# Multi-head attention on 8 cores: V buffers cleared later, stores after moves, moves split 7 and 9, V weights rounded on VectorE

## The chip, the cores and the metric

The kernel runs on the 8 cores of one Trainium2 chip, each core on its own eighth of the batch, with no talk between them. The metric is the device time in microseconds of the slowest core. The profile shows one execution; the times are those of separate runs.

## What is computed

```python
def _L0_rec_ref(x, W_Q, W_K, W_V, W_res):      # x: (512, 64, 128), 8 heads of 32
    Q = jnp.einsum('bnd,hdk->bhnk', x, W_Q)
    K = jnp.einsum('bnd,hdk->bhnk', x, W_K)
    V = jnp.einsum('bnd,hdk->bhnk', x, W_V)
    scores = jnp.einsum('bhnk,bhmk->bhnm', Q, K) * SCALE
    attn = jax.nn.softmax(scores, axis=-1)
    ctx = jnp.einsum('bhnm,bhmk->bhnk', attn, V)
    ctx = ctx.transpose(0, 2, 1, 3).reshape(x.shape[0], x.shape[1], H * ATT)
    res = x @ W_res
    return jax.nn.relu(ctx + res)
```

## The kernel before

Each core has 4096 tokens, 16 pairs of tiles of 128 tokens; LAST is pair 15. x comes in transposed (128 features on the partitions). Every projection is made of three products of rounded parts: w_lo x_hi, w_hi x_lo, w_hi x_hi, where the hi part is the number rounded to fp32r and the lo part is the rest. So x and the weights (K, Q, and V with the residual, 256, 256 and 512 columns) have to be rounded and subtracted before PE can use them.

All work is queued by hand. Each engine has its own list; a function step(s) issues its share of step s, and semaphores tie the lists together.

- TensorE (PE) in step s: attend(s - 5), then the scores of pair s in two halves (line 360), a projection of keys or queries of a later group of two pairs (line 304, project_group), and project_vr(s - 1), V and residual of the pair before. project_group_keys(1) waits until the rest x_lo of pairs 1 to 3 is there. The last two steps are written out: in step 15 first_scores(15), attend(10), project_vr(15), attend(11), second_scores(15), transpose(14); in step 16 attend(12), transpose(15), attend(13), attend(14), attend(15). keep_busy(n) issues n products of zeros that nobody reads.
- VectorE (DVE): maximum over the scores (line 603), subtraction (shift, 612 and 618), 32x32 transposes (turn, 627), the scaling of the context by the inverse sum (632, 638), and the rounding of x from pair 4 on (round_x, line 671). At the start it rounds and splits the weights of K and Q (586, 588).
- ScalarE (ACT): copies of keys, queries and V out of PSUM (478 to 515), exp (524, 530), the last ReLU (finish, 539), the rounding of x of pairs 0 to 3 (497).
- GpSimd (POOL): zeros in the four v_blocks buffers (set_zeros, 236), ones in their last columns (set_ones, 241 to 243), x_lo (rest_x, 252), rounding and splitting of the weights of V and residual (split_vr_weights, 258, 259), context plus residual (add_residual, 269).
- Moves: in pairs 0 to 13 the exponentials are put into place for attend by 16 DMA copies for every two pairs (line 188), half of them issued by SyncE (SP_BLOCKS), half by POOL (POOL_BLOCKS). Pairs 14 and 15 are turned by PE instead (transpose).
- Stores (line 198): SP issues a store of each pair after its ReLU; the last tile's store is issued by ScalarE (578). In step s SP issues the moves and then the stores of the pairs whose context is formed in step s.

The buffers rotate: v_blocks 4, res_sb 5, context_sb 4, probs_t 3, out_sb 3. The weights and x arrive in eight loads: two of weights, x of pair 1, x of pairs 2 and 3, then the weights of V and residual (line 214), then the rest of x. The x of pair 0 is loaded by ScalarE.

Of the kernel before, what the change touches and what calls it, by code (L numbers as in the profile page):

```python
# [7 lines left out]
def build_attention_program(nc: bass.Bass, x_t: bass.AP, w_t: bass.AP, out: bass.AP):  # L8
# [36 lines left out]

    WIDE = {LAST - 1, LAST}
    V_RING, R_RING, C_RING, P_RING, O_RING = 4, 5, 4, 3, 3
    SP_BLOCKS, POOL_BLOCKS = range(8), range(8, QB * QB)
    X_LOADS = [(0, PAIR), (PAIR, 2 * PAIR), (2 * PAIR, 4 * PAIR), (4 * PAIR, 8 * PAIR), (8 * PAIR, TOKENS)]

    ctx = ExitStack()
    with ctx:
# [139 lines left out]
        @block.sync  # L192
        def _(sp):
            def store(first, tiles, done, count):
                i, u = first // GT % O_RING, first % GT
                rows = out[first * TILE:(first + tiles) * TILE, :].rearrange("(t p) f -> p t f", p=TILE)
                sp.wait_ge(done, count)
                sp.dma_start(rows, out_sb[i][:, u:u + tiles, :]).then_inc(stored[i], 16)

            def step(s):  # L200
                if s % 2 == 0 and s - 1 in DMA_PAIRS:
                    sp.wait_ge(exped, s)
                    move_blocks(sp, (s - 1) // 2, SP_BLOCKS, moved)
                for q in CTX_PAIRS.get(s, []):
                    if q < LAST:
                        store(2 * q, 2, finished, q + 1)

            sp.dma_start(w_in[:, 0:F], w_t[:, 0:F]).then_inc(w_loaded[0], 16)
            sp.dma_start(w_in[:, F:2 * F], w_t[:, F:2 * F]).then_inc(w_loaded[1], 16)
            for i in range(1, len(X_LOADS)):  # L210
                a, b = X_LOADS[i]
                sp.dma_start(x_in[:, a:b], x_t[:, a:b]).then_inc(x_loaded[i], 16)
                if i == 2:
                    sp.dma_start(w_in[:, 2 * F:], w_t[:, 2 * F:]).then_inc(w_loaded[2], 16)
            for s in range(STEPS):
                step(s)
            store(TILES - 2, 1, last_finished, 1)

            groups = TILES // GT
            for i in range(O_RING):  # L220
                stores = 2 * len(range(i, groups, O_RING)) + (1 if (groups - 1) % O_RING == i else 0)
                sp.wait_ge(stored[i], 16 * stores)

        @block.gpsimd
        def _(pool):
# [8 lines left out]
            def set_zeros(buffers):  # L234
                for v in buffers:
                    in_turn(nc.gpsimd.memset(v[:, :, :, :, :, :], 0.0))
# [17 lines left out]

            def split_vr_weights():
                cols = slice(2 * F, 4 * F)
                pool.wait_ge(w_loaded[2], 16)
                in_turn(nc.gpsimd.tensor_copy(w_hi[:, cols], w_in[:, cols]))
                nc.gpsimd.tensor_tensor(w_lo[:, cols], w_in[:, cols], w_hi[:, cols].bitcast(fp32),
                                        ALU.subtract).then_inc(vr_weights_split, 1)  # L260

# [10 lines left out]
            def step(s):  # L272
# [8 lines left out]
                if s + 5 < PAIRS:  # L281
                    rest_x(s + 5)


            set_zeros(v_blocks[:2])
            rest_x(1)
            rest_x(2)
            rest_x(3)
            split_vr_weights()
            set_zeros(v_blocks[2:])  # L290
            set_ones()
            for s in range(STEPS):
                step(s)

# [1 line left out]
        def _(pe):  # L296
# [139 lines left out]
            def step(s):  # L436
# [21 lines left out]
                    transpose(LAST - 1)  # L458
                else:
                    attend(LAST - 3)  # L460
                    transpose(LAST)
                    for q in (LAST - 2, LAST - 1, LAST):
                        attend(q)

            pe.wait_ge(zeros_set, 1)
            keep_busy(8)
            project_keys(0)
            keep_busy(2)
            project_queries(0)
# [5 lines left out]
        def _(act):  # L475
# [60 lines left out]
            def finish(q):  # L536
                o = out_sb[q // 2 % O_RING][:, q % 2 * 2:q % 2 * 2 + 2, :]
                act.wait_ge(added, q + 1)
                nc.scalar.activation(o, o, ACT.Relu).then_inc(finished, 1)  # L539

            def step(s):
                if s >= 2:
                    copy_vr(s - 2)
# [17 lines left out]
            a, b = X_LOADS[0]  # L561
            act.dma_start(x_in[:, a:b], x_t[:, a:b]).then_inc(x_loaded[0], 16)
            round_x(0)
            copy_queries(0)
            round_x(1)
            round_x(2)
            round_x(3)
            copy_keys(1)
# [5 lines left out]
            exp_turned_by_pe(LAST)  # L574
            for q in (LAST - 4, LAST - 3, LAST - 2, LAST - 1):
                finish(q)
            act.wait_ge(last_finished, 2)
            act.dma_start(out[(TILES - 1) * TILE:, :],
                          out_sb[LAST // 2 % O_RING][:, GT - 1, :]).then_inc(stored[LAST // 2 % O_RING], 16)
# [2 lines left out]
        def _(dve):  # L582
            def split_w(part):
# [3 lines left out]
                dve.wait_ge(w_rounded, part + 1)  # L587
                nc.vector.tensor_tensor(w_lo[:, cols], w_in[:, cols], w_hi[:, cols].bitcast(fp32),  # L588
                                        ALU.subtract).then_inc(w_split, 1)

            def first_rest_x():
                dve.wait_ge(x_rounded, 1)
# [68 lines left out]
                nc.vector.tensor_tensor(out_sb[g % O_RING][:, 2 + u, :], vr_psum(LAST)[:, u, F:2 * F],  # L661
                                        context_sb[LAST % C_RING][:, u, :], ALU.add).then_inc(last_added, 1)

            def finish_last(u):
                o = out_sb[LAST // 2 % O_RING][:, 2 + u, :]
                dve.wait_ge(last_added, u + 1)
                nc.vector.tensor_scalar(o, o, 0.0, None, ALU.max).then_inc(last_finished, 1)

            def round_x(q):
                dve.wait_ge(x_loaded[x_load_of(q)], 16)  # L670
                nc.vector.tensor_copy(x_hi[:, columns(q)], x_in[:, columns(q)]).then_inc(more_x_rounded, 1)  # L671
# [19 lines left out]
            first_rest_x()  # L691
            split_w(1)
            copy_first_keys()
            for s in range(PAIRS):
                step(s)
            for q in (LAST - 3, LAST - 2, LAST - 1):
                context(q)
            for u in range(2):
                invert_last(u)
                scale_last(u)  # L700
                add_last(u)
                finish_last(u)


# [24 lines left out]
```

## Time and profile before

| what | value |
|---|---|
| times of two runs, median | 107.09 and 107.35, 107.22 us |
| profiled execution, its own time | 106.62 us |
| its span on the slowest core (core 0) | 104.8 us (cores 103.7 to 104.8) |
| busy, share of the span: PE, DVE, ACT, POOL | 89%, 76%, 72%, 62% |
| instructions: PE matmuls, DVE, ACT, POOL | 2219, 103, 134, 106 |
| DMA traffic | 14.48 MB, mean 138 GB/s |

The profile is of one execution, on its slowest core where no other is named. The span goes from the first to the last instruction; the execution's own time has 1.8 us more around it. Starts are in us from the start of the core's span. Matmuls are pipelined and their ends are modelled. A group of instructions names line, engine, operation, and what is written from what. PEld is PE's loading of stationary operands, which runs beside the matmuls.

### The profile page before, as it was taken

The page shows a single profiled execution, that of the slowest core. Times are in us where ns is not written, and L with a number is a line of the kernel's source. Part 1 is how long each engine was busy: PE and PEld are TensorE (multiplying, and loading weights), DVE is VectorE, ACT ScalarE, POOL GpSimd, SP SyncE. Part 2 cuts the span into 40 slices and gives each one's busy share as a digit, 9 for nine tenths or more (in the row PEclk, how much of TensorE's full clock was granted, in tenths as well). Part 3 has the DMA queues.
Part 4 walks back from the last instruction along what each step waited for, and adds up shares of the span by engine and source line. Part 5 has one row for each costly group of instructions (what it writes and reads, how often), then busy time and mean ns, then how long its engine had stood idle before and what let it go on. Part 6 is the DMA issues. An engine that isn't in the chain of part 4 may idle for free.

```text
span 104.8 us, 4995 instructions; the slowest of 8 cores (103.7 to 104.8 us)
## 1 busy us (share of the span) xinstructions
PE 93.1 (89%) x2219; PEld 72.5 (69%) x2219; DVE 79.9 (76%) x103; ACT 75.7 (72%) x134; POOL 65.0 (62%) x106
## 2 busy tenths in 40 slices
PE   5999998999999999999999999999999999986400
PEld 2367775877878777878787877878787877765300
DVE  1444999989897979897989898988888823962950
ACT  4123568889989597979797988888888869964220
POOL 7006988497269669935994399609940896422900
PEclk9999999999999999999999999999999999999996
DMA  1799200057027405834384329441854085534363
GB/s 50 196 290 357 105 9 0 6 152 233 22 61 228 117 6 147 239 98 132 106 262 125 117 69 284 143 128 30 277 159 148 6 271 173 163 105 136 72 219 84
DMA packets 10021, 14.48 MB, mean 138 GB/s; under 512 B 2192, under 2 KB 6800, under 8 KB 9872
## 3 DMA queue, kind: packets, MB, share of 16 engines
q1 hardware_dynamic: 7920, 10.23, 30.9%
q0 software_dynamic: 1792, 3.67, 12.7%
q8 instruction: 17, 0.28, 1.3%
q10 hardware_dynamic: 288, 0.26, 1.0%
q14 instruction: 4, 0.03, 0.3%
HBM read 2.62 MB, written 4.19 MB: 65 GB/s over the span
## 4 chain that ended last, share of the span: by engine, by line
PE 76%; DVE 14%; DMA 3%; issue 3%; ACT 1%
PE kq_banks L304 21%; PE score_banks L360 19%; PE vr_banks L304 19%; PE ctx_banks L426 13%; DVE row_max L603 3%; DMA w_in<-w_t 3%; DVE shifted L612 2%; DVE x_hi L671 2%; PE kq_banks L426 1%; DVE turned L627 1%; DVE shifted L618 1%; PE score_banks L403 1%; PE score_banks L426 1%; DVE out_sb L661 1%; DVE context_sb L651 1%
## 5 line engine op out<-in xcount | busy, mean ns | idle before, releaser
L188 POOL DMA_DIRECT2D probs_t<-probs x56 | 27.8, 503 | 2.5 <-ACT probs L524 2.5
L269 POOL TENSOR_TENSOR out_sb<-res_sb,context_sb 128x512 f32<-128x512 f32 x15 | 19.3, 1287 | 15.5 <-DVE context_sb L638 15.5
L511 ACT ACTIVATE v_blocks<-vr_banks 64x256 f32<-64x256 f32 x60 | 23.0, 384 | 5.2 <-PE vr_banks L304 4.7
L603 DVE TENSOR_REDUCE row_max<-score_banks 128x16 f32<-128x1024 f32 x16 | 19.6, 1223 | 7.9 <-PE score_banks L360 7.9
L360 PE MATMUL score_banks<-kT,qT 32*64 32x64 f32 x1024 | 22.2, 223 | 2.0 <-DVE shifted L612 0.4
L360 PEld LDWEIGHTS score_banks<-kT,qT 32*64 32x64 f32 x1024 | 17.9, 132 | 7.4 <-PE score_banks L360 3.4
L252 POOL TENSOR_TENSOR x_lo<-x_in,x_hi 128x256 fp32r<-128x256 f32 x15 | 10.9, 733 | 15.3 <-DVE x_hi L671 9.2
L627 DVE STREAM_TRANSPOSE turned<-shifted 128x1024 f32<-128x1024 f32 x14 | 17.4, 1246 | 0.5
L612 DVE TENSOR_TENSOR shifted<-score_banks,row_max 128x1024 f32<-128x1024 f32 x14 | 17.1, 1224 | 0.5
L426 PEld LDWEIGHTS ctx_banks<-v_blocks,probs_t 128*32 128x32 f32 (+1 forms) x864 | 13.7, 111 | 4.5 <-issue 3.9
L426 PE MATMUL ctx_banks<-v_blocks,probs_t 128*32 128x66 f32 (+1 forms) x864 | 15.9, 222 | 0.2 <-ACT v_blocks L511 0.2
L524 ACT ACTIVATE probs<-turned 128x1024 f32<-128x1024 f32 x14 | 14.7, 1052 | 0.0
L304 PE MATMUL kq_banks<-x_hi,w_lo 128*128 128x512 f32 (+1 forms) x32 | 13.8, 431 | 0.2 <-DVE w_lo L588 0.2
L304 PE MATMUL kq_banks<-x_lo,w_hi 128*128 128x512 f32 (+1 forms) x32 | 12.3, 384 | 0.0
L304 PE MATMUL kq_banks<-x_hi,w_hi 128*128 128x512 f32 (+1 forms) x32 | 12.1, 378 | 0.0
L304 PE MATMUL vr_banks<-w_lo,x_hi 128*128 128x512 f32 x30 | 11.9, 397 | 0.0
L539 ACT ACTIVATE out_sb<-out_sb 128x512 f32<-128x512 f32 x15 | 9.4, 625 | 3.5 <-POOL out_sb L269 3.5
L304 PE MATMUL vr_banks<-w_hi,x_lo 128*128 128x512 f32 x30 | 11.7, 390 | 0.0
L304 PE MATMUL vr_banks<-w_hi,x_hi 128*128 128x512 f32 x30 | 11.7, 389 | 0.0
L638 DVE TENSOR_TENSOR context_sb<-ctx_banks,inv_sum 128x512 f32<-128x512 f32 x14 | 9.7, 691 | 0.5
L493 ACT ACTIVATE qT<-kq_banks 128x1024 f32<-128x1024 f32 x7 | 7.2, 1028 | 3.6 <-PE kq_banks L304 3.6
L489 ACT ACTIVATE kT<-kq_banks 128x1024 f32<-128x1024 f32 x7 | 7.2, 1026 | 2.8 <-PE kq_banks L304 2.8
(62 smaller groups left out, 102.1 us busy)
## 6 DMA issues: line engine op xcount, KB each, us to landing
out<-out_sb SPq DMA_DIRECT2D x15, 256.0 KB, 2.9
probs_t<-probs SPq DMA_DIRECT2D x56, 64.0 KB, 3.1
probs_t<-probs POOLq DMA_DIRECT2D x56, 64.0 KB
x_in<-x_t SPq DMA_DIRECT2D x1, 1024.0 KB, 10.9
x_in<-x_t SPq DMA_DIRECT2D x1, 512.0 KB, 8.8
w_in<-w_t SPq DMA_DIRECT2D x2, 128.0 KB, 3.2
x_in<-x_t SPq DMA_DIRECT2D x1, 256.0 KB, 6.8
w_in<-w_t SPq DMA_DIRECT2D x1, 256.0 KB, 8.1
```

The costliest lines, as they stand in the source:

```text
L188: eng.dma_start(probs_t[g % P_RING][to:to + BLOCK, n, :, :, :].rearrange("p u hp k -> p (u hp k)"), probs[g % 2][BLOCK * n:BLOCK * n + BLO ...
L252: nc.gpsimd.tensor_tensor(x_lo[:, c], x_in[:, c], x_hi[:, c].bitcast(fp32), ALU.subtract).then_inc(x_split, 1)
L269: nc.gpsimd.tensor_tensor(out_sb[i][:, u, :], res_sb[q % R_RING][:, :, :], context_sb[q % C_RING][:, :, :], ALU.add).then_inc(added, 1)
L304: last = nc.tensor.matmul(psum, stationary, moving, start=(n == 0), stop=(n == 2))
L360: last = nc.tensor.matmul(score[j][N * b:N * b + N, u, 2 * c + i, :], qT[q // 2 % 2][rows, c, tok], kT[q // 2 % 2][rows, c, tok], start=Tr ...
L426: last = nc.tensor.matmul(ctx_of(q)[to, u].rearrange("p (j hp) e -> p j hp e", j=2)[:, :, hp, :], stationary, v_blocks[q % V_RING][:, u, n ...
L511: last = nc.scalar.activation(v_blocks[q % V_RING][64 * j:64 * j + 64, :, b, :, j, 0:ATT], v[:, :, j, :, :], ACT.Copy)
L524: nc.scalar.activation(probs[q // 2 % 2][:, :, u, :].rearrange("p c u k -> p c (u k)"), turned[q % 2][:, :, :], ACT.Exp, scale=SCALE).then ...
L603: nc.vector.tensor_reduce(out=row_max[q % 2][:, :], in_=score_banks[:, :].rearrange("p (h k) -> p h k", k=N), axis=AX.X, op=ALU.max).then_ ...
L612: last = nc.vector.tensor_tensor(shifted[q % 2][:, :].rearrange("p (kh h k) -> p h kh k", kh=2, h=2 * H), score_banks[:, :].rearrange("p ( ...
L627: nc.vector.transpose(turned[q % 2][:, :, :].rearrange("p c q -> p (c q)"), shifted[q % 2][:, :]).then_inc(turns_made, 1)
L638: nc.vector.tensor_tensor(context_sb[q % C_RING][:, :, :].rearrange("p u (h k) -> p u h k", h=H), ctx_of(q)[:, :, :, 0:ATT], inv_sum[q % 2 ...
```

## The change

It has seven parts.

1. Moves: SP issues 7 and POOL 9 of the 16, in place of 8 and 8.
2. Stores: in step s SP issues the stores of step s - 1, so behind the moves of step s.
3. POOL clears the second two v_blocks after the weights of Q are split and before rest_x(1), and does set_ones between rest_x(1) and rest_x(2); both stood after split_vr_weights.
4. The weights of V and residual are rounded by VectorE ahead of its first maximum (round_vr_weights); POOL waits for that and only subtracts.
5. PE: attend(13) stands ahead of transpose(15), and keep_busy(10) in place of keep_busy(8) ahead of the first keys.
6. ScalarE rounds x of pair 1 ahead of the copy of the first queries.
7. The ReLU of the last pair (finish_last, two halves of 128x256) goes from VectorE to ScalarE.

```diff
-    SP_BLOCKS, POOL_BLOCKS = range(8), range(8, QB * QB)
+    SP_BLOCKS, POOL_BLOCKS = range(7), range(7, QB * QB)
...
                     move_blocks(sp, (s - 1) // 2, SP_BLOCKS, moved)
-                for q in CTX_PAIRS.get(s, []):
-                    if q < LAST:
-                        store(2 * q, 2, finished, q + 1)
+                for q in CTX_PAIRS.get(s - 1, []):
+                    store(2 * q, 2, finished, q + 1)
...
             for s in range(STEPS):
                 step(s)
+            for q in CTX_PAIRS[LAST + 1]:
+                if q < LAST:
+                    store(2 * q, 2, finished, q + 1)
             store(TILES - 2, 1, last_finished, 1)
...
             def split_vr_weights():
                 cols = slice(2 * F, 4 * F)
-                pool.wait_ge(w_loaded[2], 16)
-                in_turn(nc.gpsimd.tensor_copy(w_hi[:, cols], w_in[:, cols]))
+                pool.wait_ge(w_rounded, 3)
                 nc.gpsimd.tensor_tensor(w_lo[:, cols], w_in[:, cols], w_hi[:, cols].bitcast(fp32),
                                         ALU.subtract).then_inc(vr_weights_split, 1)
...
             set_zeros(v_blocks[:2])
+
+            pool.wait_ge(w_split, 2)
+            set_zeros(v_blocks[2:])
             rest_x(1)
+            set_ones()
             rest_x(2)
             rest_x(3)
             split_vr_weights()
-            set_zeros(v_blocks[2:])
-            set_ones()
...
                     attend(LAST - 3)
+                    attend(LAST - 2)
                     transpose(LAST)
-                    for q in (LAST - 2, LAST - 1, LAST):
-                        attend(q)
+                    attend(LAST - 1)
+                    attend(LAST)
 
             pe.wait_ge(zeros_set, 1)
-            keep_busy(8)
+            keep_busy(10)
             project_keys(0)
...
+            def finish_last(u):
+                o = out_sb[LAST // 2 % O_RING][:, 2 + u, :]
+                act.wait_ge(last_added, u + 1)
+                nc.scalar.activation(o, o, ACT.Relu).then_inc(last_finished, 1)
...
             round_x(0)
+            round_x(1)
             copy_queries(0)
-            round_x(1)
             round_x(2)
...
                 finish(q)
+            for u in range(2):
+                finish_last(u)
             act.wait_ge(last_finished, 2)
...
+            def round_vr_weights():
+                dve.wait_ge(w_loaded[2], 16)
+                nc.vector.tensor_copy(w_hi[:, 2 * F:], w_in[:, 2 * F:]).then_inc(w_rounded, 1)
...
-            def finish_last(u):
-                o = out_sb[LAST // 2 % O_RING][:, 2 + u, :]
-                dve.wait_ge(last_added, u + 1)
-                nc.vector.tensor_scalar(o, o, 0.0, None, ALU.max).then_inc(last_finished, 1)
...
             copy_first_keys()
+            round_vr_weights()
             for s in range(PAIRS):
                 step(s)
...
                 add_last(u)
-                finish_last(u)
```

## Rows read from the trace of the kernel before

**Rows 1.** Chain that ended last, core 0, shares by engine.
```profile
PE 76%; DVE 14%; DMA 3%; issue 3%; ACT 1%
```

**Rows 2.** Timeline, head of core 0: start, duration, engine, line, operation, count, [idle before].
```profile
2.67 0.43 SPq L214 DMA_DIRECT2D w_in<-w_t  x1
...
5.25 0.43 DVE L588 TENSOR_TENSOR w_lo<-w_in,w_hi 128x256 fp32r<-128x256 f32 x1
...
9.31 1.23 DVE L603 TENSOR_REDUCE row_max<-score_banks 128x16 f32<-128x1024 f32 x1 [2.66 <-PE score_banks L360]
9.55 1.43 POOL L252 TENSOR_TENSOR x_lo<-x_in,x_hi 128x256 fp32r<-128x256 f32 x2 [0.66 <-ACT x_hi L497]
...
11.26 0.40 PE L304 MATMUL kq_banks<-x_hi,w_lo 128*128 128x512 f32 x1
...
11.83 1.25 DVE L627 STREAM_TRANSPOSE turned<-shifted 128x1024 f32<-128x1024 f32 x1
...
12.73 1.48 PE L360 MATMUL score_banks<-kT,qT 32*64 32x64 f32 x64
...
12.85 2.04 POOL L236 MEMSET v_blocks<- 128x1056 f32 x2
13.00 2.04 DVE L671 CAST x_hi<-x_in 128x256 fp32r<-128x256 f32 x2
...
16.70 0.29 POOL L243 TENSOR_SCALAR_AFFINE_SELECT identity<-ones 128x128 f32<-128x128 f32 x1
...
17.56 1.47 PE L360 MATMUL score_banks<-kT,qT 32*64 32x64 f32 x64 [0.40 <-DVE shifted L612]
```

**Rows 3.** Chain in order of time, core 4, first scores of pairs 1 and 2.
```profile
12.68 0.67 PE score_banks L360 x32
...
17.03 0.67 PE score_banks L360 x32
```

**Rows 4.** Chain in order of time, tail of core 0: start, duration, what.
```profile
93.77 0.58 PE kq_banks L426 x26
94.35 0.96 issue
95.31 0.78 PE kq_banks L426 x38
96.09 1.09 PE ctx_banks L426 x32
97.18 0.96 PE score_banks L426 x32
...
99.31 0.46 issue
...
100.92 0.29 DVE out_sb L667
```

**Rows 5.** Timeline, tail of core 0.
```profile
91.10 1.14 PE L426 MATMUL ctx_banks<-v_blocks,probs_t 128*32 128x66 f32 x64 [0.23 <-ACT v_blocks L511]
...
92.68 1.09 PE L403 MATMUL score_banks<-identity,shifted 128*128 128x128 f32 x8 [0.44 <-DVE shifted L618]
...
99.73 0.63 ACT L539 ACTIVATE out_sb<-out_sb 128x512 f32<-128x512 f32 x1 [0.60 <-POOL out_sb L269]
```

**Rows 6.** DMA queues from 92.25 to 92.50, core 0: packets, MB, share of 16 engines.
```profile
q8 instruction: 1, 0.02, 40.8%
```

**Rows 7.** DMA issues, core 0: count, KB each, us from issue to landing.
```profile
w_in<-w_t SPq DMA_DIRECT2D x1, 256.0 KB, 8.1
```

**Rows 8.** Costliest groups, core 0: count, busy, mean ns, idle before and its releaser.
```profile
L188 POOL DMA_DIRECT2D probs_t<-probs x56 | 27.8, 503 | 2.5 <-ACT probs L524 2.5
L269 POOL TENSOR_TENSOR out_sb<-res_sb,context_sb 128x512 f32<-128x512 f32 x15 | 19.3, 1287 | 15.5 <-DVE context_sb L638 15.5
```

**Rows 9.** Chain in order of time, core 3, PE's last products.
```profile
96.38 0.96 PE score_banks L426 x32
```

**Rows 10.** Stretches of 1 us on core 0 and core 3: PE, PEld, DVE, ACT, POOL, granted clock.
```profile
103.00:104.00 1.00, 0.00 (x0) 0.00 (x0) 0.00 (x0) 0.00 (x0) 0.00 (x0) 0.54 0.15 25
...
99.00:100.00 1.00, 0.00 (x0) 0.00 (x0) 0.93 (x4) 0.56 (x1) 0.00 (x0) 0.88 0.72 250
```

## The prediction

> **What bounds the kernel now.** I read the chain that ended last first, then the timeline of the head and of the tail, then the DMA queues in narrow stretches, then the granted clock. The chain is three quarters TensorE [rows 1]: from the third score matmuls on, PE runs without a gap until pair 15 is scored. So there are two places where a change can move the end: the head, up to the scores of pair 2, and the tail, from the second scores of pair 15 to the last store. Everything between keeps its length unless PE is made to wait.
>
> In the head of core 0 two things end late. VectorE's two roundings of x take 2.04 us beside Pool's clearing of v_blocks, and PE then waits 0.40 us for the shift of pair 1 [rows 2]. On core 4 there is no such wait: PE goes from the scores of pair 1 at 12.68 to those of pair 2 at 17.03, 4.35 us of its own work [rows 3]. The head is thus bound by VectorE on some cores and by PE on others.
>
> In the tail the order of core 0 is: attend(12) from 91.10, a wait of 0.44 for shift(15), transpose(15), then attend(13), which stops after 26 of its 64 matmuls for 0.96 us with nothing in the profile that it waits for [rows 4, 5]. Seven of the eight cores have this stop, at the same matmul, 0.14 to 1.23 us long; core 3 has a small one some 250 PE instructions earlier too. That, and a DMA queue of kind "instruction" that brings pieces of 0.02 MB [rows 6], point to PE running out of fetched instructions. On core 0 the last piece but one starts at about 92.25 and occupies an engine 40.8% of 16 x 0.25 us = 1.63 us, so until 93.9 [rows 6]; PE goes on at 95.31, 1.4 us later [rows 4]. On all seven cores that stop, PE goes on 1.4 to 1.6 us after the end of this piece. I read it so: a piece is asked for when PE enters the one before it, which was some 256 instructions (128 loads and matmuls) earlier, near the twelfth of the second scores of pair 15, at about 89.4 on core 0. From there to the release R = 95.31 is 5.9 us (4.6 to 6.2 over the cores), whatever PE does meanwhile.
>
> **The head, step by step.** Removed: the clearing of two v_blocks (2.04 us) beside the roundings of x, and Pool's own rounding of the V weights. The roundings of x then cost near 0.25 each instead of 1.02, which is worth about 1.5 us to VectorE alone.
>
> Added on VectorE: a wait for the third weight load ahead of the first maximum. It is issued at 2.67 and lands 8.1 us later, at 10.77 [rows 2, 7], while the first maximum starts at 9.31 now. The rounding of 128x512 isn't shown on VectorE: below, half of the 0.43 us of the 128x256 subtract beside it; above, the 2.04 us that two 128x256 roundings take beside a clearing. No clearing runs then, so I take 0.45. The first maximum starts at 11.27, 1.96 late. Queued behind it are shift, turn and the roundings of x; PE waits for the shift. Maximum and shift are 2.52 us (9.31 to 11.83) [rows 2], so scores of pair 1 can't start before 13.8 on core 0 (12.73 now).
>
> Moved on Pool: after w_lo is split (5.25 + 0.43 = 5.68) Pool clears (2.04), does rest_x(1) (0.72), then set_ones, which took from 14.89 to 16.99, 2.10 us, and only then rest_x(2) and (3), 1.43 us. That ends at 5.7 + 2.1 + 0.75 + 2.1 + 1.43 = 12.07, where it ended at 10.98 [rows 2]. PE's group keys, which need these three, start at 11.26 now; they become 0.8 late on every core, and with their 1.47 us the scores of pair 1 start at 13.54 at the earliest.
>
> So pair 1 starts at 13.8 on core 0 and 13.54 elsewhere, and 4.35 us of PE work later pair 2 starts at 18.15 and 17.89, against 17.56 on core 0 and 17.03 on core 4: 0.6 and 0.86 late. VectorE is ready before that (11.27 + 3.69 to the roundings, 0.5 for them, 2.52: 18.0). I take +0.7, with 0 to +1.2 as bounds; 0 if the load lands two us sooner and set_ones is cheaper at its new place. The two more dummy products (0.4 each) and round_x(1) ahead of copy_queries(0) delay keys and queries by less than the 1.96 us for which the maximum waits anyway; without that cover the dummies would cost up to 0.8.
>
> **The middle.** SP gives one of its eight moves of a group to Pool, 0.5 us on Pool each [rows 8]. Pool's 15 additions waited 15.5 us in all for VectorE [rows 8], so seven more moves, 3.5 us, fit into that; queued behind them are x_lo (two steps ahead of its use) and the additions (rings of 4 and 5). Uncovered, each would cost at most its 0.5. On SP the moves no longer stand behind a store that waits for ScalarE; PE nowhere waits for a move, so that is worth nothing here, and stores one step late have two groups of ring left. Sum: 0, bounds 0 to +0.3.
>
> **The tail.** attend(13) moves ahead of transpose(15). If the stop were a fixed 0.96, this would fill the 0.44 us wait and gain just that. By my reading of the fetch it does the opposite. The place where PE runs dry lies at a fixed count of instructions: two dummies more (4 instructions) and transpose(15) (16) behind it instead of ahead put it at matmul 26 + 8 - 2 = 32 of attend(13). PE gets there at 91.10 + 1.07 + 0.53 = 92.7 instead of 94.35 and still waits for R, 2.6 us. After R, before: 38 matmuls (0.78), attend(14) 1.09, attend(15) 0.96: 2.83 [rows 4]. After R, now: 32 matmuls 0.65, transpose(15) 1.09, 1.09, 0.96: 3.79 [rows 4, 5]. The transposes that ran while the piece was on its way now run after it: +0.96.
>
> A rule of the Trainium skill (Runtime: NRT & Kernel Launch, "Instruction fetch mechanics") speaks for the other reading: PE's instruction memory is 128 KiB and is refilled in blocks of 256 instructions, with the cost of a crossing mostly hidden. By it the stop wouldn't move with the order, and the tail would gain 0.44; the 0.96 us on core 0 and the lag of 1.4 us behind the piece [rows 4, 6] speak against it.
>
> The last ReLUs go to ScalarE. VectorE loses a 0.50 us step between its two rounds (99.27 to 99.77) and the last 0.29 [rows 4]. ScalarE's finish(14), 0.63, starts at 99.73, R + 4.4 [rows 5]; it follows attend(14), 0.96 later, less 0.2 since Pool's additions no longer queue: R + 5.2 to 5.8. Then two ReLUs of half a tile, between 0.3 and 0.63 each, taken as 0.45: the last ends at R + 6.7, where it is 101.21 - 95.31 = R + 5.9 now. Tail: +0.8.
>
> **The clock.** The new idle time of PE is 1.5 to 2.8 us, by core (the old waits and stop come to 0.3 to 1.7). After PE's last matmul the granted clock fell to its lower level, 1.2 GHz, at about 99.76 on core 3, 2.4 us after the end of PE at 97.34; on core 0 it stayed at 2.4 GHz until about 103.1, 4.9 us after 98.14 [rows 9, 10]. An idle stretch of 2.6 us therefore takes some cores into the fall and not others. With eight cores, of which the slowest counts, and four with 2.5 us or more, I hold it likelier than not that one falls. Price: 3.79 us of PE work are left at R; if the fall comes 0.4 us later, 3.4 us take twice as long, attend(15) ends at R + 7.2, but then VectorE isn't backed up, and from there to the last ReLU it is 1.6 us instead of 2.9: R + 8.8 in place of 6.7, +2.1. Bounds 0.8 (matmuls bound by more than the array clock) to 2.5; I take 1.5, since the core that falls need not be the one with the latest R.
>
> **The sum.** The profiled execution took 106.62 us with a span of 104.8; the runs' median is 107.22, 0.60 more. Head +0.7, middle 0, tail +0.8, clock +1.5: +3.0, so 109.6 on the profiled basis and 110.2 as a median, 2.8% over 107.22.
>
> **Rivals.**
> A, the forecast: the transposes fall behind the fetch and the clock falls on a core: 110.2 (109.3 to 111.5). Chance 0.52.
> B, the same without a fall: +1.5, 108.7 (107.6 to 109.4). For it: core 0 kept its clock for 4.9 us. Chance 0.30.
> C, not slower: the stop is a fixed length or vanishes. Then the tail gains 0.44 and 0.2 of ReLUs, and up to 0.96 if the stop goes; with a head of +0.7 to -0.5 that is 105.7 to 107.3, 106.8 at the likeliest. It decides if PE resumes attend(13) by about R - 1. For it: the piece's lag is inferred, not recorded. Against: it fits on seven cores within 0.2 us. Chance 0.12.
> D, the order works as in B but the head gains 0.5, because the load lands early: 107.4. Against: 8.1 us to landing. Chance 0.06.
>
> A measurement of this kernel can tell about 2% from no change, that is 2.1 us. Slower by over 2% (above 109.36) is most of A and the edge of B: 0.50. Faster by over 2% (below 105.08) needs all of C at once: 0.03. Within: 0.47. The range 106.8 to 111.4 leaves out half of C and the upper edge of A.
>
> **What would show it.** Head: the first maximum near 11.3, right after a rounding of w_hi; PE idle before the group keys, until about 12.0; roundings of x at 0.25. Tail: a stop of 1.5 to 2.8 us at about matmul 32 of attend(13), transposes after it, R about 5 to 6 us after the second scores of pair 15; on some core a granted clock of 0.5 behind it. Wrong if attend(13) runs through, if the maximum starts near 9.5, or if the additions on Pool start to wait for moves.

## The result and the profile after

The changed kernel takes 108.73 us (median of 19 runs, 107.81 to 109.71) against 107.30 for the kernel before, measured beside it: a ratio of 1.0121, 95% interval 1.009 to 1.0153. It is slower, but by 1.2%, not by the 2.8% forecast. The time lies inside the range and on rival B's 108.7. The profiled execution took 108.89 us, with spans of 104.6 to 107.2 us.

The page of the slowest core (core 2): first the chain that ended last by engine, then the two groups of [rows 8].

```profile
PE 72%; ACT 7%; POOL 5%; issue 4%; DMA 3%; DVE 3%; POOLq 1%
...
L188 POOL DMA_DIRECT2D probs_t<-probs x63 | 31.2, 502 | 3.2 <-ACT probs L527 3.2
...
L270 POOL TENSOR_TENSOR out_sb<-res_sb,context_sb 128x512 f32<-128x512 f32 x15 | 19.3, 1289 | 15.5 <-DVE context_sb L652 15.5
```

Pool issues seven more moves, 3.4 us of them, and its additions wait the same 15.5 us for VectorE as in [rows 8]: up to there the moves fit into idle time. VectorE has all but left this core's chain (14% on core 0 in [rows 1], 3% here); Pool has entered it (5%), and ScalarE has grown from 1% to 7%.

The head on core 1, from the timeline (start, duration, engine, line, operation, count, [idle before]):

```profile
5.71 2.02 POOL L238 MEMSET v_blocks<- 128x1056 f32 x2 [2.88 <-DVE w_lo L598]
...
7.80 0.72 POOL L254 TENSOR_TENSOR x_lo<-x_in,x_hi 128x256 fp32r<-128x256 f32 x1
8.47 1.59 POOL L243 MEMSET v_blocks<- 64x16 f32 x8
...
9.57 0.43 DVE L603 CAST w_hi<-w_in 128x512 fp32r<-128x512 f32 x1 [3.04 <-DMA w_in<-w_t]
...
9.91 1.22 DVE L617 TENSOR_REDUCE row_max<-score_banks 128x16 f32<-128x1024 f32 x1
...
10.66 1.42 POOL L254 TENSOR_TENSOR x_lo<-x_in,x_hi 128x256 fp32r<-128x256 f32 x2
...
12.13 0.50 PE L306 MATMUL kq_banks<-x_hi,w_lo 128*128 128x512 f32 x1 [0.78 <-POOL x_lo L254]
...
13.59 0.46 DVE L680 CAST x_hi<-x_in 128x256 fp32r<-128x256 f32 x2
```

Pool does clearing, one x_lo, the ones, then the other two x_lo, which end at 12.08; PE waits 0.78 us for them before the group keys at 12.13, instead of going on at 11.26 as in [rows 2]. Cores 2 and 6 wait likewise (0.77 and 0.87), the other five 0.06 or less. The roundings of x have fallen from 2.04 to 0.46. The weights landed sooner than the 8.1 us of [rows 7], in 5.8 to 7.0 us on seven cores, so the first maximum starts between 9.2 and 10.4 there; of these only core 1 waits for them, 0.7 us. Only core 6 had them late (8.4 us, maximum at 11.98). The 8.1 was core 0's; over the cores the same load took 5.8 to 8.1 us in the trace before, too. On cores 3, 4 and 7 something else binds; from the chain of core 3 in order of time (start, duration, what, count):

```profile
1.27 4.45 PE ctx_banks L436 x10
5.71 1.28 PE kq_banks L306 x6
```

The ten dummy products run until 5.71, and the first keys, which started at about 4.8 before, queue behind them. Scores of pair 2 start at 17.76 to 18.94 over the cores, the middle of the eight at 18.15 (16.96 to 18.50 and 17.41 before): +0.74.

The tail of core 0, from its chain in order of time. R is, as in the prediction, the moment at which PE goes on behind the stop, here 95.00:

```profile
92.77 0.67 PE kq_banks L428 x32
93.44 1.56 issue
95.00 0.67 PE kq_banks L428 x32
95.67 1.02 PE score_banks L405 x8
96.70 1.11 PE ctx_banks L428 x32
...
98.12 0.70 DVE context_sb L652
...
98.93 1.30 POOLq L52
...
100.25 0.63 ACT out_sb L542
100.88 0.61 ACT out_sb L547 x2
```

The stop now stands after matmul 32 of attend(13), on all eight cores; its length is 1.56, 1.94, 1.84, 0.56, 0.74, 1.84, 0.19 and 1.81 us on cores 0 to 7. The transposes (L405) run behind it. The last ReLU ends at 101.49, so at R + 6.5, and core 0 kept its clock up to there. Cores 1 and 2 did not. Core 2, its chain and then its stretches of 1 us (PE, PEld, DVE, ACT, POOL, granted clock):

```profile
93.35 1.84 issue
95.19 0.67 PE kq_banks L428 x32
95.86 1.45 PE score_banks L405 x8
97.30 1.98 PE ctx_banks L428 x32
...
102.36 0.61 ACT out_sb L547 x2
```

```profile
95.00:96.00 1.00, 0.81 (x34) 0.72 (x34) 0.08 (x1) 0.00 (x0) 0.47 (x1) 1.00 0.00 0
96.00:97.00 1.00, 1.00 (x8) 0.90 (x6) 0.86 (x2) 0.51 (x1) 0.02 (x1) 0.65 0.06 16
97.00:98.00 1.00, 1.00 (x16) 0.77 (x16) 0.00 (x0) 0.74 (x3) 1.00 (x1) 0.50 0.00 0
...
99.00:100.00 1.00, 1.00 (x28) 1.00 (x26) 0.65 (x2) 0.49 (x1) 0.00 (x0) 0.64 0.62 206
```

The granted clock goes from 1.00 (2.4 GHz) to 0.50 (1.2 GHz) about 1 us after PE resumed, and begins to come back some 3 us later (0.64). Attend(14) takes 1.98 instead of 1.11, and the last ReLU ends at R + 7.8, 1.3 us later than on core 0; on core 1 at R + 7.6. With the profiled one there are 20 executions, of which one in the slow state (109.71 us) is left out here and in the ratio. Of the other 19, 8 have a core whose mean granted clock is 0.970 or less, and in all 8 it is the slowest core: their median is 108.9 us, that of the other 11 is 108.3. The two longest, 109.27 and 109.41, are among the 11. The kernel before has no such core in the 22 executions beside the first four experiments.

The last ReLU is not the end. The last store, issued by ScalarE, on core 0 before and after (KB, us from issue to landing):

```profile
out<-out_sb ACTq DMA_DIRECT2D x1, 128.0 KB, 3.1
out<-out_sb ACTq DMA_DIRECT2D x1, 128.0 KB, 3.9
```

From the end of the last ReLU to the end of the span core 0 takes 4.76 us, where it took 3.59. From R to the end of the span it is 11.25 us on core 0 and 11.8 and 12.0 on cores 1 and 2: there the last store lands 3.1 and 2.3 us after its issue, and of the 1.1 and 1.3 us by which the last ReLU is later, 0.6 and 0.7 are left at the end.

### The profile page after: what moved, and what is told of

Read it like the earlier page. It is cut to its first block, busy times and chain, and to the rows that moved or that the text cites. A ratio compares the mean times of both kernels' runs of the same rounds, so it can differ in the third digit from the quotient of the medians.

```text
span 107.2 us, 4999 instructions; the slowest of 8 cores (104.6 to 107.2 us)
## 1 busy us (share of the span) xinstructions
PE 94.7 (88%) x2220; PEld 74.0 (69%) x2221; DVE 78.2 (73%) x102; ACT 76.1 (71%) x136; POOL 68.0 (63%) x112
## 4 chain that ended last, share of the span: by engine, by line
PE 72%; ACT 7%; POOL 5%; issue 4%; DMA 3%; DVE 3%; POOLq 1%
PE kq_banks L306 22%; PE vr_banks L306 18%; PE score_banks L362 18%; PE ctx_banks L428 12%; ACT v_blocks L514 4%; DMA w_in<-w_t 3%; POOL x_lo L254 2%; POOL v_blocks L238 2%; PE score_banks L405 1%; PE kq_banks L428 1%; POOLq L52 1%; ACT res_sb L518 1%; POOL v_blocks L243 1%; ACT probs_t L533 1%; ACT out_sb L542 1%
## 5 line engine op out<-in xcount | busy, mean ns | idle before, releaser
L188 POOL DMA_DIRECT2D probs_t<-probs x63 | 31.2, 502 | 3.2 <-ACT probs L527 3.2
L270 POOL TENSOR_TENSOR out_sb<-res_sb,context_sb 128x512 f32<-128x512 f32 x15 | 19.3, 1289 | 15.5 <-DVE context_sb L652 15.5
L428 PEld LDWEIGHTS ctx_banks<-v_blocks,probs_t 128*32 128x32 f32 (+1 forms) x864 | 14.5, 114 | 4.4 <-issue 4.4
L428 PE MATMUL ctx_banks<-v_blocks,probs_t 128*32 128x66 f32 (+1 forms) x864 | 16.8, 226 | 0.0
```

What stands on the lines that cost most here:

```text
L188: eng.dma_start(probs_t[g % P_RING][to:to + BLOCK, n, :, :, :].rearrange("p u hp k -> p (u hp k)"), probs[g % 2][BLOCK * n:BLOCK * n + BLO ...
L270: nc.gpsimd.tensor_tensor(out_sb[i][:, u, :], res_sb[q % R_RING][:, :, :], context_sb[q % C_RING][:, :, :], ALU.add).then_inc(added, 1)
L428: last = nc.tensor.matmul(ctx_of(q)[to, u].rearrange("p (j hp) e -> p j hp e", j=2)[:, :, hp, :], stationary, v_blocks[q % V_RING][:, u, n ...
```

## The experiments

The first four ran beside the kernel before at 107.58 us on one chip, the others on another chip, where it took 106.87.

**The order of PE undone.** The changed kernel with the transposes ahead of attend(13) again.

```diff
                     attend(LAST - 3)
-                    attend(LAST - 2)
                     transpose(LAST)
-                    attend(LAST - 1)
-                    attend(LAST)
+                    for q in (LAST - 2, LAST - 1, LAST):
+                        attend(q)
```

> The changed kernel with one part undone: transpose(15) again ahead of attend(13). Theory (PE runs dry of fetched instructions at a fixed instruction count; what stands behind that point is paid after the release): the stop moves back from matmul 32 to about matmul 24 of attend(13), is under 1.3 us, no core's granted clock falls before attend(15) ends, and the time is 1.2 to 1.8 us under the changed kernel: 107.0 to 107.5. Rival (the order gains its 0.44 us, and the 1.4 us come from the head or the new ReLUs): 0.3 to 0.6 us slower than the changed kernel, 109.0 to 109.3.

107.60 us, ratio 0.9993 (0.9959 to 1.0027). PE's timeline on core 0:

```profile
93.37 1.09 PE L405 MATMUL score_banks<-identity,shifted 128*128 128x128 f32 x8 [0.60 <-DVE shifted L631]
94.39 0.56 PE L428 MATMUL kq_banks<-v_blocks,probs_t 128*32 128x66 f32 x24
95.73 0.79 PE L428 MATMUL kq_banks<-v_blocks,probs_t 128*32 128x66 f32 x40 [0.78 <-issue]
```

The stop stands at matmul 24, two back from the 26 of [rows 4], as two dummies more (four instructions) would have it; it is there on six cores, 0.2 to 0.8 us long, and no clock falls in the trace. On core 0 the issue of the last store comes at R + 5.7, where with the new order it came at R + 6.5. The order costs 1.0121 against 0.9993: 1.3%, 1.4 us. On core 0 R and the end of the span lie 9.86 us apart here and 11.25 with the new order, 1.4 more, without a fall of the clock in either.

**The order alone.** The same edit the other way round, in the kernel before.

> The kernel before with one part added: attend(13) ahead of transpose(15). Theory: the stop stands at matmul 34 of attend(13) (no two dummies more), 1 to 2.8 us long; attend(15) ends about 3.8 us after the release instead of 2.8; on some runs the clock falls on one of the slowest cores; 0.8 to 1.8 us slower than before, 108.1 to 109.1. Rival (the order is good and other parts cost): 0.4 us faster than before, 106.9.

109.61 us, 1.0171 (1.0115 to 1.0227). Core 5, PE's timeline, then its granted clock:

```profile
92.94 0.74 PE L426 MATMUL kq_banks<-v_blocks,probs_t 128*32 128x66 f32 x34
96.04 1.10 PE L426 MATMUL kq_banks<-v_blocks,probs_t 128*32 128x66 f32 x30 [2.35 <-issue]
97.07 1.97 PE L403 MATMUL score_banks<-identity,shifted 128*128 128x128 f32 x8
```

```profile
96.00:97.00 1.00, 0.96 (x30) 0.85 (x29) 0.00 (x0) 0.00 (x0) 0.00 (x0) 0.52 0.00 0
```

The stop is at matmul 34, 32 plus the two of the dummies, on seven cores. On core 5 it lasted 2.35 us, and the clock was down when PE came back: 30 matmuls in 1.10 us, eight transposes in 1.97 instead of 1.09. Core 4 stood 2.35 us as well and kept its clock (1.00 from 96 to 97), and so did core 7, the slowest of this execution with 107.9 us, which came late to the second scores of pair 15 (91.23 us). On core 2 PE stood 2.20 us ahead of attend(12) instead; what it waited for the trace doesn't name. By itself the order makes the kernel before slower.

**The head undone.** The changed kernel with parts 3, 4 and 6 and the two dummies taken back.

```diff
+                pool.wait_ge(w_loaded[2], 16)
+                in_turn(nc.gpsimd.tensor_copy(w_hi[:, cols], w_in[:, cols]))
...
-            pool.wait_ge(w_split, 2)
-            set_zeros(v_blocks[2:])
             rest_x(1)
-            set_ones()
...
+            set_zeros(v_blocks[2:])
+            set_ones()
...
-            keep_busy(10)
+            keep_busy(8)
...
-            round_x(1)
             copy_queries(0)
+            round_x(1)
...
-            round_vr_weights()
```

> The changed kernel with its head undone: clearing and ones late on Pool, V weights rounded by Pool, keep_busy(8), x of pair 1 rounded after the copy of the queries. Theory H (the new head costs, and the loss arrives at the end): scores of pair 2 start at 17.0 to 17.6 on most cores instead of 17.8 to 18.9, and the time is 0.5 to 0.8 us under the changed kernel, 108.0 to 108.2. Theory F (the release of the last instructions comes at much the same time whatever the head does): 0 to 0.3 us under it, 108.4 to 108.7. Rival: the old head, with its roundings beside the clearing, is slower: over 109.

108.43 us, 1.0051 (1.0006 to 1.0096): the head accounts for 0.7%, 0.75 us, though the interval just overlaps that of the changed kernel (1.009 to 1.0153).

**The stop filled.** The changed kernel with five more products of zeros, which nobody reads, ahead of attend(13).

```diff
                     attend(LAST - 3)
+                    pe.wait_ge(exped, LAST)
+                    for _ in range(5):
+                        nc.tensor.matmul(kq_banks[:, 0:512], zeros[:, 0:128], zeros[:, :], start=True, stop=True)
                     attend(LAST - 2)
```

> The changed kernel with five products of zeros, which nobody reads, between attend(12) and attend(13), into the bank that attend(13) then overwrites: they fill the idle time ahead of the stop, and put 10 more instructions ahead of it. Theory (the clock falls on a core when PE idles about 2 us there, and that is what lifts the median over the undisturbed 107.9): the stop is at matmul 27, shorter by about 1 us, no clock falls before attend(15) ends, and the time is 0.5 to 0.9 us under the changed kernel: 107.8 to 108.2. Rival (the clock plays no part): 0.1 to 0.4 us slower, since five more matmuls of attend(13) stand behind the release.

109.36 us, 1.0141 (1.0077 to 1.0206). PE's timeline on core 5 and on core 2:

```profile
92.88 1.25 PE L465 MATMUL kq_banks<-zeros 128*128 128x512 bf16 x5
94.06 0.65 PE L428 MATMUL kq_banks<-v_blocks,probs_t 128*32 128x66 f32 x27
95.88 0.78 PE L428 MATMUL kq_banks<-v_blocks,probs_t 128*32 128x66 f32 x37 [1.16 <-issue]
```

```profile
95.50 1.25 PE L465 MATMUL kq_banks<-zeros 128*128 128x512 bf16 x5
96.68 1.32 PE L428 MATMUL kq_banks<-v_blocks,probs_t 128*32 128x66 f32 x64
```

The stop is at matmul 27, five back, at most 1.16 us long, and the clock held up to the end of attend(15). The time didn't fall all the same: on a core that gets there after the release, as core 2 with its late head, there is no stop to fill and the 1.25 us are pure delay. So this doesn't price the clock.

**What is left: moves, stores and ReLUs.** The kernel before with parts 1, 2 and 7.

```diff
-    SP_BLOCKS, POOL_BLOCKS = range(8), range(8, QB * QB)
+    SP_BLOCKS, POOL_BLOCKS = range(7), range(7, QB * QB)
...
+                for q in CTX_PAIRS.get(s - 1, []):
+                    store(2 * q, 2, finished, q + 1)
...
+            for u in range(2):
+                finish_last(u)
             act.wait_ge(last_finished, 2)
...
-                finish_last(u)
```

> The kernel before with only the stores behind the moves, the moves 7 and 9, and the last ReLUs on ScalarE: neither the new head nor the new order on PE. By subtraction of the runs so far (changed kernel with the old order 0.9993 of before; the new head about +0.7%) these parts gain 0.7%. Theory: ratio 0.991 to 0.996; the last ReLU ends 5.7 us after the release instead of 5.9, and the release itself comes 4.5 to 5.5 us after the start of pair 15's second scores instead of 5 to 6.5. Rival (the parts do not add up; these are worth only the 0.2 us of the ReLUs): 0.997 to 1.000, with the release as late as before.

106.61 us, 0.9982 (0.9962 to 1.0003). A stop on one core of eight, 0.33 us. The gain is smaller than expected. The trace shows one reason when it is set beside the next experiment's, which has the stores alone: Pool's closing instruction, a DRAIN (line 52). From the instructions of that line (count, duration in ns, start in us), on core 0 with the stores alone and then here:

```profile
L52 POOLq DRAIN  x1: 6052/6052/6052, 96.2 to 96.2; - x1
L52 POOLq DRAIN  x1: 6616/6616/6616, 96.5 to 96.5; - x1
```

It ends 4.66 us after Pool's last addition in the three kernels where Pool issues 56 moves, and 5.23 in the eleven where it issues 63, on every core of every trace. Here it ends last on seven cores, and the span ends 0.2 us behind it. So from the second scores of pair 15 to the end it is 14.8 to 14.9 us on the cores without a stop, against 14.25 to 14.44 with the stores alone, though the last ReLU ends 0.25 earlier. No run has the moves 7 and 9 without the ReLUs; that the seven moves are the reason is argued from the count.

**The stores alone.** The kernel before with part 2 only.

> The kernel before with one part: stores behind the moves. Theory (SP's last moves are done about a microsecond sooner, so less traffic stands ahead of the instruction piece that PE waits for): the release comes about 0.5 us sooner after pair 15's second scores, ratio 0.993 to 0.997. Rival (PE waits for no move and no store, so nothing changes): 0.998 to 1.003, and the release as late as before.

106.37 us, 0.9962 (0.9939 to 0.9985). PE's timeline on core 0:

```profile
91.85 1.09 PE L405 MATMUL score_banks<-identity,shifted 128*128 128x128 f32 x8 [0.79 <-DVE shifted L620]
92.87 1.14 PE L428 MATMUL kq_banks<-v_blocks,probs_t 128*32 128x66 f32 x64
```

Attend(13) runs through on all eight cores. Stores behind the moves are worth 0.4%, which I had put at nothing. What moved in SP's queue on core 0: its eight moves of the last group end 0.6 us ahead of the second scores of pair 15 (87.67 and 88.28), where they ended 0.45 us behind them before (89.56 and 89.11).

**The stores held back.** Is the stop shorter because store traffic is out of the way? The kernel with parts 1, 2 and 7, its stores from pair 9 on held until attend(12) is done.

```diff
                 for q in CTX_PAIRS.get(s - 1, []):
+                    if q == LAST - 6:
+                        sp.wait_ge(attended, 2 * (LAST - 3) + 2)
                     store(2 * q, 2, finished, q + 1)
```

> The kernel of e5_rest with SP's stores from pair 9 on held until attend(12) is done, about 92.3: no store's traffic stands between PE's entry into its last but one piece of instructions (about 89.4) and the arrival of the next. Theory (store traffic is what delays that piece): it starts within 1.5 us of the entry instead of 2 to 3, takes 1.0 us instead of up to 2.0, PE stops for under 0.3 us, and the time is 0.4 to 1.0 us under e5_rest. Rival (the delay is the fetch's own): the piece starts as late as in e5_rest, and the time is the same, or up to 0.5 us longer for the stores that come later.

106.63 us, 0.9989 (0.996 to 1.0018): one stop, of 0.13 us on core 6, and no time gained. The piece starts 0.5 to 2.5 us after PE enters the one before it, as without the holding. Store traffic isn't what sets its start.

**The clearing alone.** The kernel with parts 1, 2 and 7, and the clearing of the second two v_blocks early; the ones, the weights and the dummies stay as before.

```diff
             set_zeros(v_blocks[:2])
+            pool.wait_ge(w_split, 2)
+            set_zeros(v_blocks[2:])
             rest_x(1)
...
             split_vr_weights()
-            set_zeros(v_blocks[2:])
             set_ones()
```

> The kernel of e5_rest with one part of the head: the second two v_blocks cleared after the weights of Q are split; the ones stay late, Pool rounds the V weights, eight dummies. Theory (the cost of the new head is the order of the ones ahead of x_lo, the wait for the weights and the dummies; the early clearing by itself is good): roundings of x take 0.25 us each, the scores of pair 2 start at 17.0 to 17.2 where x is there in time, PE never waits for the shift of pair 1; 0 to 0.4 us under e5_rest. Rival (the early clearing delays x_lo of pair 1): PE waits ahead of the keys of pair 1, 0.2 to 0.5 us over e5_rest.

106.11 us, 0.9939 (0.9916 to 0.9962), faster than both kernels by 0.6% and 1.8%. From the timeline of core 5:

```profile
13.37 0.47 DVE L676 CAST x_hi<-x_in 128x256 fp32r<-128x256 f32 x2
...
17.45 1.47 PE L363 MATMUL score_banks<-kT,qT 32*64 32x64 f32 x64
```

The roundings of x take 0.47, and PE nowhere waits for the shift of pair 1. This is the gain that the clearing alone brings, 0.4%; the intervals with and without it meet at 0.9962.

**From there, one part each.** To this fastest version I added, one by one: the ten dummies, the ones ahead of rest_x(2), the weights of V on VectorE, and the new order.

```diff
-            keep_busy(8)
+            keep_busy(10)
```

> The kernel of e7_rest_early_zeros (0.9939 of before) with ten dummies in place of eight ahead of the first keys. Theory (they delay the first keys by 0.85 us and nothing behind them has that much slack on every core): the first keys start at 5.7 instead of 4.8, the scores of pair 2 at 17.8 instead of 17.1 on the cores whose loads are in time; 0.2 to 0.6 us over e7_rest_early_zeros, 0.996 to 0.999. Rival (the slowest core is one with late loads, and there PE waits anyway): no difference, 0.992 to 0.996.

```diff
             rest_x(1)
+            set_ones()
             rest_x(2)
             rest_x(3)
             split_vr_weights()
-            set_ones()
```

> The kernel of e7_rest_early_zeros with set_ones between rest_x(1) and rest_x(2) on Pool. Theory (the prediction's step: x_lo of pair 3 is done near 12.05, and PE waits for it ahead of the group keys): PE idles about 0.8 us there on the cores whose loads are in time, the scores of pair 2 start near 17.9 on them; 0.2 to 0.6 us over e7_rest_early_zeros, 0.996 to 0.999. Rival: no difference in the time, 0.992 to 0.996, since the slowest core has late loads.

```diff
-                pool.wait_ge(w_loaded[2], 16)
-                in_turn(nc.gpsimd.tensor_copy(w_hi[:, cols], w_in[:, cols]))
+                pool.wait_ge(w_rounded, 3)
...
             copy_first_keys()
+            round_vr_weights()
```

> The kernel of e7_rest_early_zeros with the V weights rounded by VectorE ahead of its first maximum. Theory (the prediction's step, by landing times): on cores whose weights land after 9.5 the first maximum waits for them, up to 2 us, and the scores of pair 2 are up to 0.7 later; which cores these are changes from run to run, one or two of eight as a rule; 0 to 0.5 us over e7_rest_early_zeros, 0.994 to 0.998. Rival (the roundings free Pool and x_lo comes sooner): faster by 0.1 to 0.3 us, 0.991 to 0.993.

```diff
+                    attend(LAST - 2)
                     transpose(LAST)
-                    for q in (LAST - 2, LAST - 1, LAST):
-                        attend(q)
+                    attend(LAST - 1)
+                    attend(LAST)
```

> The kernel of e7_rest_early_zeros with attend(13) ahead of transpose(15), the part that cost 1.3 to 1.7% in the other two kernels. Here PE hardly stops, so the order has 0.44 us to gain if the release is soon enough. Theory (what stands behind the release counts, 3.8 us instead of 2.9): a stop of 0.5 to 1.8 us at matmul 34 of attend(13) on most cores, 0.5 to 1.2 us over e7_rest_early_zeros, 0.999 to 1.006. Rival (without the late release the order gains its wait): 0.2 to 0.4 us under it, 0.990 to 0.992.

| added to the version with 0.9939 | us | ratio to the kernel before | adds |
|---|---|---|---|
| ten dummies | 106.75 | 0.9971 (0.9942 to 1.0) | 0.3% |
| ones ahead of rest_x(2) | 107.42 | 1.0040 (1.0007 to 1.0073) | 1.0% |
| weights of V on VectorE | 107.24 | 0.9985 (0.9948 to 1.0022) | 0.5% |
| new order | 107.69 | 1.0062 (1.003 to 1.0094) | 1.2% |

With the ones moved, which costs more than expected, PE waits 0.9 to 1.0 us for x_lo on all eight cores; from the timeline of core 4:

```profile
12.37 0.50 PE L307 MATMUL kq_banks<-x_hi,w_lo 128*128 128x512 f32 x1 [0.97 <-POOL x_lo L254]
```

With the weights on VectorE it is the landing that counts: on core 1 it rounded them at 10.85, on core 2 at 11.30. With the new order the stop is at matmul 34 on seven cores, 0.4 to 1.84 us long, and behind the longest the clock fell. PE's timeline on core 3:

```profile
94.98 0.66 PE L429 MATMUL kq_banks<-v_blocks,probs_t 128*32 128x66 f32 x30 [1.84 <-issue]
95.57 1.43 PE L406 MATMUL score_banks<-identity,shifted 128*128 128x128 f32 x8
96.93 2.03 PE L429 MATMUL ctx_banks<-v_blocks,probs_t 128*64 128x66 f32 x32
```

So the ones, placed alone, cost 1.1 us, near the 0.8 that the prediction gave Pool's branch, and the order 1.3 us, where tail and clock were 2.3 in the prediction. For the dummies and the weights the intervals overlap with that of the version they were added to, so these two costs can't be told from nothing.

## Why the prediction missed, step by step

**Where it failed: the clock, +1.5 us.** The mechanism came, its size did not. I had put PE's idle time at 1.5 to 2.8 us; the stop lasted 0.2 to 1.9. The reason lies in R. I took the release to follow the second scores of pair 15 by the same time as before, whatever else changes. Counted from the start of those scores, it followed them by 5.4 to 6.5 us on the seven cores that stopped before, and by 3.9 to 5.6 now. So the stops were shorter: the clock fell on two cores of eight in the trace, and a core shows it in 8 of 19 executions, not in most. A fall also costs less than the 1.5 I took: 1.3 us at the last ReLU of core 2, 0.6 to 0.7 at the end of the span, and 0.6 between the median of those 8 executions and that of the others. With 0.6 in place of 1.5 the sum is +2.1 instead of +3.0. That the 0.6 is the price of the falls is read off which executions have them; no run took the falls away and left the rest as it was. The 1.4 that the order measured don't split into a tail of 0.8 and a clock of 0.6, since core 0 shows all 1.4 behind R without a fall, while its R came 0.7 sooner after the second scores (5.25 against 5.92 us).

**The second miss, and the reason for the first: the middle, 0.** The stores behind the moves gain 0.4% by themselves, and the stop went with them. They also move R. In the two kernels without this part (before, and the order alone) the piece starts 2.5 to 3.4 us after PE enters the one before it, on 15 of 16 cores; in the twelve with it, after 0.5 to 2.9, and on 35 of 96 cores under 1.4. Where SP's moves end relative to PE is the only difference I can show; why the piece then starts earlier stays open. With the 0.4% the sum is +1.7, against the 1.3 measured. That the moves cost nothing was not right either: they fit into Pool's idle time, but its closing instruction ends 0.57 us later behind the last addition with 63 of them.

**The head, +0.7.** Measured 0.75 with the whole head undone. Of its two branches only one was there: Pool's order made x_lo 0.8 late (12.08 on core 1, 12.07 predicted). VectorE's branch, the maximum at 11.27, came on core 6 alone; the weights landed in 5.8 to 7.0 us elsewhere. I had read the landing on one core, where the trace before had 5.8 to 8.1 us over the eight. I had called a maximum near 9.5 a sign that the prediction is wrong, and it came, but Pool's branch gave the same delay where PE waits for it. The dummies I took as covered by VectorE's wait. That cover wasn't there, and on cores 3, 4 and 7 they became the bound. So that the size came out is in part luck. The parts don't add up: ones, weights and dummies sum to 1.8% one by one, less 0.4% for the clearing, where the head as a whole costs 0.7%. That all three delay the same waiting point would explain it; no run shows it.

**The place of the stop** held: matmul 32, and 24, 27 and 34 in the other kernels, as the count of instructions has it; the stop of core 2 with the order alone, ahead of attend(12), is the one exception. PE goes on 1.1 to 1.6 us after the end of the piece's transfer. On core 0 of the changed kernel the DMA queues from 92.00 to 92.25 (packets, MB, share of 16 engines) have the piece:

```profile
q8 instruction: 1, 0.02, 42.1%
```

That is 1.68 us of one engine, so until about 93.7, and R is 95.00. The rule of the Trainium skill that the prediction weighed (Runtime: NRT & Kernel Launch, "Instruction fetch mechanics") calls a crossing mostly hidden; its blocks of 256 instructions agree with the count, but the 0.2 to 2.35 us of these stops do not agree with hidden, and here the measurement decides.

**The tail, +0.8:** R + 6.5 on core 0 against 6.7 predicted, so +0.6. ScalarE's full ReLU took the 0.63 assumed; the two halves took 0.61 together, not 0.9. But the sum stopped at the last ReLU and put what follows at nothing without a reason. On core 0 of the two profiles, of which neither has a fall before the last ReLU, the spans differ by 1.45 us: the second scores of pair 15 start 0.64 later (89.75 against 89.11), R follows them 0.95 sooner (5.25 against 6.20), the last ReLU ends 0.59 later behind R, and the end comes 1.17 later behind the ReLU: 0.82 until the last store has landed, the rest until the engines have closed. Two terms that I had at nothing, -0.95 and +1.17, nearly cancel.

Rival B, with the chance 0.30, gave the time that came, but by luck and not by its own condition: the clock did fall, in part of the executions, and the earlier release gave back much of what the falls and the longer end cost. Rivals C and D didn't come: the stop neither stayed at its length nor vanished, and the head gained nothing.

**What stays open.** What sets the 0.5 to 3.4 us between PE's entering a stretch of instructions and the start of the next piece's transfer; it isn't the traffic of the last stores. The moves 7 and 9 and the ReLUs on ScalarE weren't run each by itself; together with the stores they gave 0.9982 where the stores alone gave 0.9962, and the intervals overlap; the traces have 0.4 to 0.6 us between the two, at the end. Why the last store takes 3.9 us to land on core 0, and why one core falls and another with the same stop doesn't, is not shown.

## What to carry to other kernels

Where the matmuls get small, count instructions: here PE spends 128 instructions in 1.07 us, and goes on behind a stop only 3.7 to 5.5 us after it entered the block of 256 before it; independent work belongs ahead of such a stop, not behind it. Price a moved piece of set-up by what queues behind it on its engine: the clearing gained 0.4%, the ones moved two places up cost 1.0%. Where a penalty strikes some cores and not others, sum it by how often it strikes, not by its full size. And follow a tail to the last instruction of every engine: here 3.4 to 4.8 us of the span lie behind the last ReLU, before and after.

## What the runs showed of the hardware that was not expected

VectorE's rounding of 128x512 takes 0.43 us on core 1, beside Pool's narrow memsets, and twice that beside a subtraction on Pool. The timeline of core 6:

```profile
11.04 1.60 POOL L254 TENSOR_TENSOR x_lo<-x_in,x_hi 128x256 fp32r<-128x256 f32 x2 [0.40 <-ACT x_hi L500]
...
11.13 0.93 DVE L603 CAST w_hi<-w_in 128x512 fp32r<-128x512 f32 x1 [4.07 <-DMA w_in<-w_t]
```

The rounding takes 0.93, and Pool's subtractions 0.80 each instead of the 0.71 of core 1. The Trainium skill (GPSIMD Engine Reference, "Key points") says that Pool shares its interfaces to SBUF with VectorE, with contention for VectorE's instructions that run in a two-port performance mode or have two inputs in SBUF. The 0.93 against 0.43 agrees with such a contention; in which mode the rounding ran no run shows.

The granted clock fell after an idle time of only 1.84 to 1.94 us, where after PE's last matmuls it took 2.4 and 4.9 us in [rows 9, 10]; and cores 5 and 7 stood for 1.84 and 1.81 us in the same execution and kept it. Core 2 had waited another 0.20 us just ahead of attend(13). With the order alone, cores 4 and 5 both stood for 2.35 us, and only core 5 fell.

Pool's closing instruction follows its last addition by a fixed time, 4.66 us with 56 moves issued and 5.23 with 63, and where the stores have landed by then it sets the end of the span.
